# Edge scores of a graph layer: encoding one step ahead, and the matching matrix built on ScalarE in two passes

## What was changed

The encoding of a unit is issued one unit ahead of the target fetch, into a bank of its own per parity; its constant column (a 1 in front of each head) is set once in the ReLU's buffers, and the matmul makes 256 columns instead of 264. The matching matrix moves from VectorE (`is_equal`) to ScalarE: |target lane - own lane| behind the first ReLU of a step, and ReLU(1 - that) behind the third, for the step ahead. Groups are collected over 104 steps instead of 100, and the rings of partial scores grow from 8 to 11.

```diff
-    return 2 + (g - EARLY) * 100 // (NG - 1 - EARLY) if g >= EARLY else 0
+    return 2 + (g - EARLY) * 104 // (NG - 1 - EARLY) if g >= EARLY else 0
-SPREAD = 8
+SPREAD = 11
...
+            def encode(q, s, i, k):
+                u, b = q * QUAD + k, k % 2
+                if k == 0:
+                    pe.wait_ge(att_in[s], 48 * (i + 1))
+                if again(u, 2):
+                    pe.wait_ge(enc_ready, u - 1)
+                for e in range(2):
+                    last = nc.tensor.matmul(enc_flat[b][:, e, :], att[:, s, (2 * k + e) * P:(2 * k + e + 1) * P],
+                                            wparts[:], start=True, stop=True)
+                last.then_inc(enc_made, 1)
+
             def expand(q, s, i):
                 blk = load_blocks(nc, mybir.EngineType.PE, block_row, q)
-                pe.wait_ge(att_in[s], 48 * (i + 1))
-                pe.wait_ge(onehotT_ready, q + 1)
                 for k in range(QUAD):
                     u, b = q * QUAD + k, k % 2
-                    if again(u, 1):
-                        pe.wait_ge(enc_ready, u)
-                    for e in range(2):
-                        last = nc.tensor.matmul(enc_ps[:, e, :], att[:, s, (2 * k + e) * P:(2 * k + e + 1) * P],
-                                                wparts[:], start=True, stop=True)
-                    last.then_inc(enc_made, 1)
+                    if k + 1 < QUAD:
+                        encode(q, s, i, k + 1)
+                    elif not isinstance(q, int) or q + 1 < NQ:
+                        encode(q + 1, (s + 1) % R, i + (s + 1) // R, 0)
+                    if k == 0:
+                        pe.wait_ge(onehotT_ready, q + 1)
...
+            def distances(q):
+                act.wait_ge(dl_in[q % R], 16 * (q // R + 1))
+                if q >= 1:
+                    act.wait_ge(onehotT_ready, q)
+                nc.scalar.activation(away[:], dl_all[:, q % R, :], ACT.Abs, bias=minus_lane[:]).then_inc(away_ready, 1)
+
+            def matches(q):
+                act.wait_ge(away_ready, q + 1)
+                if q >= 2:
+                    act.wait_ge(hdst_made, QUAD * (q - 1))
+                nc.scalar.activation(onehotT[:, q % 2, :, :].rearrange("p k e -> p (k e)"), away[:], ACT.Relu,
+                                     bias=c.ones[:, 0:1], scale=-1.0).then_inc(onehotT_ready, 1)
+
             def relu(q, s, i):
...
-                    nc.scalar.activation(enc[:, b], enc_ps, ACT.Relu).then_inc(enc_ready, 1)
+                    nc.scalar.activation(encoded(b)[:, :, :, 1:HW].rearrange("p e h d -> p (e h) d"),
+                                         enc_ps[b].rearrange("p e h d -> p (e h) d"), ACT.Relu).then_inc(enc_ready, 1)
+                    if k == 0 and q + 1 < NQ:
+                        distances(q + 1)
+                    if k == 2 and q + 1 < NQ:
+                        matches(q + 1)
...
-            def onehots(q, s, i):
-                dve.wait_ge(dl_in[s], 16 * (i + 1))
-                if again(q, 2):
-                    dve.wait_ge(hdst_made, QUAD * (q - 1))
-                V.tensor_scalar(onehotT[:, s % 2, :, :].rearrange("p k e -> p (k e)"), dl_all[:, s, :], c.lane[:],
-                                None, ALU.is_equal).then_inc(onehotT_ready, 1)
...
-            pipeline(dve, NQ, [(0, onehots), (0, mix_tile(normalise_q), NM), (3, mix_tile(add_residual), NM),
-                               (0, close, NQ + 4), (1, score), (0, find_cuts)], R, straight=NQ)
+            pipeline(dve, NQ, [(0, mix_tile(normalise_q), NM), (3, mix_tile(add_residual), NM),
+                               (0, close, turns[-1] + 3), (1, score), (0, find_cuts)], R, straight=NQ)
```

More of the change, by code:

```diff
@@ L220, in front @@
         small, other = (Pieces(field) for field in (dl.rearrange("p n e -> p (n e)"), keys))
-        ew, ew_rest = other.take(HX)[0:4], sb("ew_rest", [4, HX])[:]
-        ew_parts = other.take(3 * HX // 2, BF16)[0:4].rearrange("p (j n) -> p j n", j=3)
+        ew, ew_rest = other.take(D)[0:4], sb("ew_rest", [4, D])[:]
+        ew_parts = other.take(3 * D // 2, BF16)[0:4].rearrange("p (j n) -> p j n", j=3)
         stats = pieces.take(NT * 6).rearrange("p (t n) -> p t n", n=6)
@@ L853, in spread_turns @@
         turns.append(turn)
-    assert turns == sorted(turns) and turns[-1] < NQ + 2 and max(t - q for q, t in enumerate(turns)) <= SPREAD - 2
+    assert turns == sorted(turns) and max(t - q for q, t in enumerate(turns)) <= SPREAD - 2
     return turns
@@ L897, in mix_tile, with score_edges_and_mix @@
     return run
-def score_edges_and_mix(nc, c, wparts, hrows, htab, mtab, attr_parts, dlrows, src, block_row, tile_row, alpha, msg, mix,
+def score_edges_and_mix(nc, c, wparts, hrows, htab, mtab, attr_parts, dlrows, src, block_row, tile_row, alpha, s_src, msg, mix,
                         ksum, b_out, qtab, xntab, ytab, ss, keytab, key_rows, cuttab, cut_rows, cut, cuts_within):
@@ L914, in score_edges_and_mix @@
         enc, prod = sb("enc", [P, 2, 2, HX]), sb("eprod", [P, 2, 2, HX])
-        red, s_src = (sb(n, [P, SPREAD, TILES, HEADS]) for n in ("red", "s_src"))
+        red = sb("red", [P, SPREAD, TILES, HEADS])
         turns = spread_turns()
@@ L923, in score_edges_and_mix @@
             sem("enc_made"), sem("enc_ready"), sem("hdst_made"), sem("eprod_ready"))
+        ones_ready = sem("ones_ready")
+        away, away_ready = sb("away", [P, TILES * P], BF16), sem("away_ready")
+        minus_lane, lane_ready = sb("minus_lane", [P, 1]), sem("minus_lane_ready")
         red_ready, sum_step, alpha_ready = sem("red_ready"), sem("sum_step"), sem("alpha_ready")
@@ L940, in score_edges_and_mix @@
         block = ctx.enter_context(nc.Block())
-        enc_ps = c.banks[:, 0:2, 0:HX]
+        enc_ps = [c.ps[b].rearrange("p (e h d) -> p e h d", e=2, h=HEADS) for b in (0, 1)]
+        encoded = lambda b: enc[:, b].rearrange("p e (h d) -> p e h d", h=HEADS)
+        enc_flat = [c.ps[b].rearrange("p (e n) -> p e n", e=2) for b in (0, 1)]
         hdst_ps = [c.banks[:, b:b + 2, 0:HX] for b in (2, 4)]
@@ L1039, in attend @@
                 last.then_inc(att_made, 1)
+            encode(0, 0, 0, 0)
             pipeline(pe, NQ, [(1, mix_tile(transpose_q), NM), (2, mix_tile(attend), NM), (0, expand)], R)
@@ L1099, in fetch_cuts @@
                     nc.scalar.activation(cut[:, 1:RL], cut[:, 1:RL], ACT.Copy, accum_out=cuts_within[:])
+            act.wait_ge(lane_ready, 1)
+            distances(0)
+            matches(0)
             pipeline(act, NQ, [(1, mix_tile(copy_qT), NM), (3, mix_tile(squares), NM), (0, relu), (0, keep),
-                               (0, spread_s_src, NQ + 2), (0, fetch_cuts)], R, straight=NQ)
+                               (0, spread_s_src, turns[-1] + 1), (0, fetch_cuts)], R, straight=NQ)
             for s in range(R):
@@ L1109, in _ @@
             V.memset(b_full[:], 0.0).then_inc(b_zero, 1)
+            V.tensor_scalar(minus_lane[:], c.lane[:], -1.0, None, ALU.mult).then_inc(lane_ready, 1)
             V.memset(att[:], 0.0).then_inc(att_zero, 1)
-            def onehots(q, s, i):
-                dve.wait_ge(dl_in[s], 16 * (i + 1))
-                if again(q, 2):
-                    dve.wait_ge(hdst_made, QUAD * (q - 1))
-                V.tensor_scalar(onehotT[:, s % 2, :, :].rearrange("p k e -> p (k e)"), dl_all[:, s, :], c.lane[:],
-                                None, ALU.is_equal).then_inc(onehotT_ready, 1)
+            for b in range(2):
+                V.memset(encoded(b)[:, :, :, 0:1].rearrange("p e h d -> p (e h) d"), 1.0).then_inc(ones_ready, 1)
+            dve.wait_ge(ones_ready, 2)
             def score(q, s, i):
@@ L2013, in build @@
         build_constants(nc, c)
-        edge_words, low_words = 2 * NS + ET + SLOTS * HEADS + RL // 2 + 1 + SG * 5 * P, max(NT * HX, NT * AW, 2 * RL)
+        edge_words, low_words = 2 * NS + ET + SLOTS * HEADS + RL // 2 + 1 + SG * 5 * P + SPREAD * TILES * HEADS, max(NT * HX, NT * AW, 2 * RL)
         w1_words, acc_words = EXPERTS * KC * HIDDEN, NT * AW
@@ L2025, in build @@
         cut_rows = pieces.take(SG * P, BF16).rearrange("p (g n) -> p g n", g=SG)
+        s_src = pieces.take(SPREAD * TILES * HEADS).rearrange("p (q k h) -> p q k h", q=SPREAD, k=TILES)
         block_row, tile_row = (pieces.take(SG * P, I32)[0:1] for _ in range(2))
@@ L2036, in build @@
             sb = lambda name, shape, dt=F32: edge_ctx.enter_context(nc.sbuf_tensor(name, shape, dt))
-            wparts = sb("wparts", [P, HX], BF16)
+            wparts = sb("wparts", [P, D], BF16)
             with ExitStack() as dense_ctx:
@@ L2055, in build @@
                 mix_weights(nc, c, io["w_out"], mix, ksum)
-                score_edges_and_mix(nc, c, wparts, hrows, htab, mtab, attr_parts, dlrows, src, block_row, tile_row, alpha, msg,
+                score_edges_and_mix(nc, c, wparts, hrows, htab, mtab, attr_parts, dlrows, src, block_row, tile_row, alpha, s_src, msg,
```

(3 more changed lines are left out.)

## What the kernel has to compute

```python
alpha = jnp.einsum('ehd,hd->eh', h_src, a_src) + jnp.einsum('ehd,hd->eh', h_dst, a_dst)
enc = jax.nn.relu(edge_attr @ edge_W.T + edge_b).reshape(-1, H, D)
alpha = alpha + jnp.sum(enc * h_dst, axis=-1)
alpha = jnp.where(alpha >= 0, alpha, 0.2 * alpha)
```

## The kernel as it stood

| | |
|---|---|
| median of 3 runs (lowest to highest) | 2902.45 us (2902.09 to 2910.92) |
| the profiled execution: its time, its span | 2898.49 us, 2896.7 us |
| PE, DVE, ACT, POOL busy, whole span | 80%, 68%, 33%, 40% |
| mean granted TensorE clock | 0.913 |
| last ReLU of the stage ends | 1240.1 us |

### Profiler output for the unedited kernel

One profiled execution on the slowest core, in us unless ns is written; L12 is line 12 of the kernel. 1 busy time (PEld: TensorE's weight loads), 2 busy tenths in 40 slices (PEclk: granted clock), 3 DMA queues, 4 the chain that ended last, 5 costly groups with the idle time before them and its releaser, 6 DMA issues. The chain is left out here.

```text
span 2896.7 us, 49666 instructions
## 1 busy us (share of the span) xinstructions
PE 2311.7 (80%) x10496; PEld 1680.4 (58%) x10497; DVE 1960.1 (68%) x4279; ACT 943.9 (33%) x2390; POOL 1172.3 (40%) x1086
## 2 busy tenths in 40 slices
PE   2888577777687777734999999551899999999997
PEld 1555355555555555423777777441577777777775
DVE  7445589889887999888999998672233333444333
ACT  5445334444444444433434334110111111111111
POOL 4067477777777777211311110176111112121111
PEclk9999799999998999957999999655899999999999
DMA  6779688988988888404999998584222222222221
GB/s 168 253 236 317 218 266 275 289 281 292 289 277 265 282 284 283 143 0 138 297 293 295 293 295 273 184 303 155 46 34 33 33 33 34 35 33 33 34 34 22
DMA packets 301578, 532.17 MB, mean 184 GB/s; under 512 B 48063, under 2 KB 183036, under 8 KB 288684
## 3 DMA queue, kind: packets, MB, share of 16 engines
q1 hardware_dynamic: 227596, 287.51, 31.6%
q0 software_dynamic: 58736, 135.68, 19.1%
q10 hardware_dynamic: 15152, 108.04, 9.7%
HBM read 346.81 MB, written 184.23 MB: 183 GB/s over the span
## 5 line engine op out<-in xcount | busy, mean ns | idle before, releaser
L544 POOL DMA_INDIRECT msg<-htab,big x784 | 766.6, 978 | 337.4 <-issue 236.7
L1016 PE MATMUL banks<-big,onehotT 128*128 x1760 | 515.4, 419 | 57.3 <-DVE eprod L1127 56.9
L1880 POOL DMA_INDIRECT out<-big,node x105 | 163.1, 1554 | 708.3 <-DVE big L1985 701.1
L1445 PE MATMUL banks<-msg,onehot 128*128 128x264 f32 x1760 | 421.4, 393 | 21.0 <-DVE msg L1400 13.5
L1016 PEld LDWEIGHTS banks<-big,onehotT 128*128 128x128 f32 x1760 | 323.7, 204 | 125.9 <-issue 78.4
L1933 PE MATMUL banks<-w,big 128*128 x1680 | 381.6, 381 | 2.4 <-DVE big L1976 2.4
L1911 PE MATMUL banks<-big 128*128 x840 | 380.4, 596 | 0.4 <-issue 0.2
L1445 PEld LDWEIGHTS banks<-msg,onehot 128*128 128x128 f32 x1760 | 327.1, 191 | 90.8 <-issue 37.5
L1051 ACT ACTIVATE enc<-banks 128x528 f32<-128x528 f32 x440 | 267.7, 608 | 326.5 <-PE banks L1010 243.5
L1933 PEld LDWEIGHTS banks<-w,big 128*128 128x128 f32 x1680 | 320.8, 191 | 90.4 <-issue 52.4
L1127 DVE TENSOR_TENSOR eprod<-banks,enc 128x528 f32<-128x528 f32 x440 | 305.4, 705 | 89.4 <-PE banks L1016 55.1
(11 more groups left out here) (322 smaller groups left out, 2715.2 us busy)
## 6 DMA issues: line engine op xcount, KB each, us to landing
msg<-mtab SPq DMA_DIRECT2D x440, 264.0 KB, 3.6
mtab<-msg ACTq DMA_DIRECT2D x98, 1056.0 KB, 5.4
dl_all<-dlrows SPq DMA_DIRECT2D x110, 256.0 KB
big<-xs SPq DMA_DIRECT2D x105, 132.5 KB, 2.1
msg<-htab,big POOLq DMA_INDIRECT x784, 4.0
big<-in_w1t SPq DMA_DIRECT2D x8, 1024.0 KB, 10.6
w<-in_w2t SPq DMA_DIRECT2D x8, 1024.0 KB, 12.7
att_cols<-attr_parts SPq DMA_DIRECT2D x330, 24.0 KB
```

The source lines that it names most:

```text
L544: nc.gpsimd.indirect_dma_start(msg[:, slot, k, :], None, htab, bass.IndirectOffsetOnAxis(ap=src[:, t:t + 1], axis=0)).then_inc(gathered, 16)
L1016: last = nc.tensor.matmul(hdst_ps[b][:, e, :], onehotT[:, s % 2, 2 * k + e, :], hrows[:, bass.ds(blk[k], 1), :].rearrange("p o n -> p (o n)"),
L1445: last = nc.tensor.matmul(bank(mine[k]), onehot[:, s, 2 * k + e, :], msg[:, s, 2 * k + e, :], start=False, stop=(e == 1), skip_group_check ...
```

## Expected

GpSimd's gathers were taken to pace the edge scoring, leaving the last collection near 1190 us; four fewer turns behind it save some 28 us, less about 8 for trailing sums: 20 us less, 2882 us, range 2858 to 2906.

## Timing with the edit

New time over old: 0.9853, so faster.

The kernel took 2864.18 us (median of 4 runs, 2860.37 to 2869.88) against 2905.88 us beside it: a ratio of 0.9853, 95% interval 0.9836 to 0.987, 41.7 us less.

A forecast was written before the change was run, and what follows sets the result against it.

The forecast's parts named there:

- The tail: Edge scoring, last collection to last copy, 52 us: four fewer turns save some 28, trailing score sums cost about 8.
- the last group is collected near 1190 us as before: End of edge scoring: gathers keep their pace, 80 groups over 104 turns of 7.85 us, so the last collection stays.
- the low end of the range: 2858 us, the case in which the gathers themselves shorten once VectorE's pass is gone.
- What bounds the stage: Edge scoring: GpSimd paces it with 588 gathers of 972 ns, 1.28 us each with issue, waiting only 1.5 us.
- ScalarE's room: Edge scoring: with two added passes of 1.0 us each, ScalarE needs 7.2, perhaps 7.6 us of a 7.85 us turn.
- the feared 8.2 us: Slower case: ScalarE needs 8.2 us a turn, GpSimd's ring waits, 36 us lost against 20 gained, 2918 us; slower 0.14.
- 1.9 us of waiting a step: Edge scoring: ReLUs wait 181.2 us for TensorE, 1.9 a turn; encoding ahead takes most of it away.

## Looking back

### Why the prediction was right, and where its size was off

**The main cause.** Taking the matching pass (0.77 us a step) off VectorE brought the gain, in two ways. It shortened the step of the scoring (TensorE's, ScalarE's and VectorE's work on eight tiles of edges): with the pass back on VectorE, and encoding ahead and the 104-step schedule kept, the kernel took 2905.1 us, no less than before; with the pass still there but VectorE's sums cut by 0.74 us a step it took 2878.0 us. By their ratios to the kernel before, 0.9998 and 0.99, the step is worth 0.98%, about 28 us. The rest, from ratio 0.99 (0.9883 to 0.9918) to the changed kernel's 0.9853 (0.9836 to 0.987), is 0.47%, about 14 us: the pass had also been lengthening gathers, from 949 to 972 ns in the mean. The traces bear this out: with the pass on VectorE and its sums cut, the stage's 648 gathers took 12.7 us more in all than in the changed kernel, with the same pauses between them, and the last group was collected 13.4 us later.

**Direction and range: right.** The forecast was 2882 us, 2858 to 2906; measured were 2864.2 us. The forecast gain of 20 us was about half of the 41.7 us.

**The tail: right.** The prediction put the gain behind the last collected group: four fewer steps there, less some trailing copies, 20 us. Measured were 23.1 us (56.6 to 33.4, up to the next stage's first copy). With groups collected over 100 steps again the kernel took 2882.0 us, 17.8 more than the changed kernel, and nearly all of it was in that tail (51.0 us). So the four steps are worth 17.6 us; the other 5.5 us of the shorter tail came without them, and where from is not shown.

**The step that failed: "the last group is collected near 1190 us as before".** It came at 1177.7. The prediction took the mean gather of 972 ns as GpSimd's own pace, and named a shorter one only as the low end of the range, without a price. The price stood in the trace: 15.4 us of excess between 400 and 1150 us on gathers that overlap the pass, 0.3 us on the others. This was the missing term of the sum; measured were 14.9 us less over the stage's 648 gathers. Of it 12.9 us show in the time of the last collection, as the stage's first gather started at 357.5 us before and at 359.9 after. About 2 us more came off the rest of the program, as much as that start differs between the traces.

**What bounds the stage: half right.** The prediction said that GpSimd paces it. The kernel before had two paces that agreed: gathers that waited 1.5 us for the scoring, and scoring that waited 1.3 us for gathers, as ScalarE's copies out of collected groups show (400 to 1150 us):

```profile
L553 ACT COPY big<-msg 128x64 f32<-128x64 f32 x74 | 22.0, 297 | 1.3 <-DMA msg<-htab,big 1.3
```

An expectation built on gathers alone, 2880 us with the pass back on VectorE, missed by 25 us: at 8.11 us a step, too long for 104 steps, the ring of gathered groups filled and gathers stood still for 25 us between 400 and 1150 us. A spare VectorE pass of the same length beside ScalarE's matrix cost nearly the whole gain as well (2901.7 us).

**ScalarE's room: right in sum, off in its terms.** A pass took 1.14 us where 1.0 was forecast, but a ReLU behind one starts 1.04 us after it, as here on ScalarE's timeline of the kernel after:

```profile
970.45 1.14 ACT L1064 ACTIVATE away<-dl_all,minus_lane 128x1024 bf16<-128x1024 bf16 x1
971.49 0.58 ACT L1079 ACTIVATE enc<-banks 128x512 f32<-128x512 f32 x1
```

The Trainium skill, "ScalarE: Activation LUTs", section "What ACT_TABLE_LOAD costs", gives 280 ns plus 0.833 ns an element with a per-partition bias, which by its figures is an estimated 1.13 us for 1024, and 93 ns of overlap; the rows agree. ScalarE's issue time ahead of the small copies shrank from 1.8 to 1.0 us a step (98.3 us over 98.75 steps). With 5.2 us busy a step it kept 7.59 us; the feared 8.2 us did not come.

**Encoding ahead: worth something only with the passes on ScalarE.** It is ahead by one unit, a quarter of a step, not by a step as the title has it. The forecast had it remove 1.9 us of waiting a step. With the pass on VectorE, it and the 104-step schedule together were worth nothing (2905.1 us); with the passes on ScalarE, taking it back cost 15 us (2879.2 us), and ReLUs then waited 65.6 us for TensorE, not 181.2. So about 25 us of the gain stay without it. The prices of the 104 steps and of encoding ahead are conditions of the same gain and do not add up with the 28 and 14 us.

### What to carry to other kernels

When two engines keep the same pace, neither shows waits, and lightening one of them gains only where it does not meet the other. Here, with VectorE's sums cut and the gathers still long, the last group was collected at 1191.1 us, as before (1190.5), and only what stood behind it shrank, from 56.6 to 35.4 us. Look for work whose leaving helps both, and retime the schedule between them in the same change: the changed kernel with the old 100 steps took 17.8 us more. Before taking an instruction's mean as its engine's own pace, set its slow instances against what the other engines ran at that moment. An engine that idles can take over a pass that is longer there (two of 1.14 us for one of 0.77 us); issuing what it waits for earlier was worth another 15 us here.

### What the runs showed of the hardware that was not expected

An indirect gather on GpSimd is delayed by a VectorE pass only at certain moments of it. In the trace of the kernel before, 400 to 1150 us, a gather that overlaps no matching pass took 0.946 us in the mean. All 50 gathers under which the pass had started 0.08 to 0.75 us earlier were longer, 1.02 to 1.48 us. None of the 24 in which it started between 0.06 us before and 0.07 us after their own start was (at most 0.949). All 19 in which it started 0.11 to 0.47 us after were longer again, 0.97 to 1.34 us, and of the 34 in which it started later, one. GpSimd's rows of two gathers and then VectorE's of the passes at them, the first 0.10 us ahead, the second 0.02 us behind:

```profile
960.91 1.47 POOL L544 DMA_INDIRECT msg<-htab,big  x1 [0.30 <-issue]
985.59 0.95 POOL L544 DMA_INDIRECT msg<-htab,big  x1 [0.30 <-issue]
```

```profile
960.81 0.74 DVE L1116 TENSOR_SCALAR onehotT<-dl_all,lane 128x1024 f32<-128x1024 bf16 x1
985.61 0.74 DVE L1116 TENSOR_SCALAR onehotT<-dl_all,lane 128x1024 f32<-128x1024 bf16 x1
```

Nor was the one-tensor form alone at fault: a spare `is_equal` with two tensor operands of 592 elements raised the mean gather from 949 to 964 ns, like a spare one-tensor pass of 1024 (965). But the two forms did not delay at the same moments. Started 0.1 to 0.48 us after the gather, the one-tensor pass lengthened all 13 gathers (1.00 to 1.33 us), the two-tensor pass none of 11 (at most 0.948); started 0.07 us or more ahead, they lengthened 35 of 35 and 28 of 40. So the nearly equal means do not show that the two delay alike.

On the other hand, the products (PSUM and SBUF operands) and the sums by head overlapped most gathers of the changed kernel. The 402 gathers that overlap these two alone have a mean of 0.946 us, and none took over 0.962: they delay none. Why these do not and the others do was not isolated here.
